# Masked scores get their offset on VectorE instead of POOL, the last turn goes by half tiles, and all step lists are new

### What does this kernel compute?

```python
def attention(q, k, v, mask):                       # layer 0: self (S) and cross (C)
    scores = jnp.einsum('bhqd,bhkd->bhqk', q, k) / jnp.sqrt(jnp.float32(HD))
    scores = scores * mask - 10000.0 * (1.0 - mask)
    return jnp.einsum('bhqk,bhkd->bhqd', jax.nn.softmax(scores, axis=-1), v)
...
qkv = layernorm(x, ln1_s, ln1_b) @ w_qkv + b_qkv
x = x + merge_heads(attention(q, k, v, ltor_mask)) @ w_ao + b_ao
q = layernorm(x, ln2_s, ln2_b) @ w_q + b_q          # k, v from encoder_states @ w_kv + b_kv
x = x + merge_heads(attention(q, k, v, cross_mask)) @ w_co + b_co
x = x + gelu(layernorm(x, ln3_s, ln3_b) @ w1 + b1) @ w2 + b2
...
q, k, v = x @ Wq + bq, enc @ Wk + bk, enc @ Wv + bv  # layer 1 (G): 32 query heads on 8 key heads
scores = jnp.einsum('bkgld,bksd->bkgls', q, k) * scale + mask
x = softmax(scores) @ v @ Wo + bo + x
return (x - mu) * jax.lax.rsqrt(var + 1e-6) * gamma + beta
```

### What was edited?

DVE now adds the offset itself, right after it has multiplied the scores by the mask, and waits for its own first step in between; POOL has no step on the scores left. A step may end in a or b and then covers one 128-token half of its tile. In the last turn most steps of the projections, the layernorms, the MLP and the store are such halves, and the waits name the half that is needed. The lists of all five engines are new, those of the first and middle turns too. The diff, cut:

```diff
 PE_ORDERS = ("""
...
 """, """
-PT1G10 H03 H02 H00 H01 Y00 PO1G1 Y01 Y02 Y03 OP1G XT0 PT1S00 PT1S10 QP0G PO1S1 PO1S0 SC0G0 LN01 OP1S KP1C SC0G1
-KP0S LN12 V0C QP1C QP0S KP0G SC1C0 PT0G11 PT0G10 PT0G01 V0S PT0G00 SC0S0 KP0C V1G PO0G1 PO0G0 PT1C00 PT1C10
-PO1C0 PO1C1 ET1 PT0S10 OP1C PT0S00 PO0S1 PO0S0 OP0G LN13 OP0S H11 H13 H10 H12 Y10 Y11 LN02 Y12 QP0C Y13 SC0C0
-XT1 V1C QP1G LN11 SC1G0 V1S QP1S PT0C00 KP1S SC1G1 PT0C10 V0G PT1G00 PO0C1 SC1S0 PO0C0 KP1G PT1G10 PT1G01 OP0C
-PT1G11 PO1G0 PO1G1 LN03 H02 H01 H03 H00 OP1G PT1S00 Y00 PT1S10 Y01 Y02 Y03 PO1S0 XT0 PO1S1 QP0G SC0G0 OP1S SC0G1
-KP1C V1G LN12 QP1C PT0G01 SC1C0 PT0G00 PT0G11 PT0G10 PO0G1 PO0G0 PT1C00 PT1C10 PO1C0 PO1C1 OP0G OP1C LN13 H10
-H13 H11 H12 Y10 Y11 Y12 Y13 XT1 QP1G SC1G0 PT1G01 SC1G1 PT1G00 PO1G0 PT1G11 PT1G10 PO1G1 OP1G
+H00 H01 H03 PT1G10 Y00 Y01 PO1G1 Y02 Y03 OP1G XT0 PT1S00 QP0G LN01b PT1S10 SC0G0 PO1S0 PO1S1 V0Sb V0C PT0G01
+OP1S QP0Sb SC0G1 PT0G00 LN01a KP1C LN12 QP0Sa QP1C V0Sa SC1C0 KP0Sb KP0Sa KP0C SC0S0a V1G PT0G10 PO0G0 PT1C10
+PT1C00 PO1C1 PO1C0 PT0G11 OP1C SC0S0b PT0S00 PO0G1 PO0S0 KP0G OP0G PT0S10 LN13 OP0Sa PO0S1 H11 H10 H13 OP0Sb H12
+LN02a Y10 QP0Ca Y11 SC0C0a LN02b Y12 Y13 QP0Cb XT1 SC0C0b QP1G PT0C00 LN11b SC1G0 LN11a ET1 PO0C0 V1C V1Sa V1Sb
+OP0Ca KP1Sa PT1G00 PT1G01 SC1G1 PT0C10 QP1Sa V0G QP1Sb KP1Sb PT1G10 SC1S0a LN03a PO0C1 PT1G11 PO1G0 SC1S0b OP0Cb
+KP1G PO1G1 PT1S00 H01a OP1G H02a H00a H03a LN03b PO1S0 H01b Y00a Y01a Y02a Y03a OP1Sa H03b XT0a H00b QP0Ga H02b
+V1G PT1S10 SC0G0 Y00b Y01b Y02b LN12a KP1C Y03b QP1Ca PO1S1 XT0b SC1C0a PT0G00 OP1Sb QP0Gb SC0G1 PT0G01 PT1C00
+PO0G0 PO1C0 LN12b QP1Cb OP1Ca PT0G11 SC1C0b PT0G10 OP0Ga PO0G1 LN13a PT1C10 OP0Gb PO1C1 H10a H13a OP1Cb H12a
+H11a Y10a Y11a LN13b Y12a Y13a H10b XT1a H11b QP1Ga Y10b SC1G0 H12b H13b Y11b Y12b Y13b XT1b QP1Gb PT1G00 SC1G1
+PT1G01 PO1G0 PT1G10 PT1G11 OP1Ga PO1G1 OP1Gb
...
 POOL_ORDERS = ("""
-ST01 ST11 XB1S XB0S SC0S10 SC0S00 ST02 XB0C SC0C10 SC0C00 SC1S00 SC1S10 ST03 XB0M ST12 ST01 XB1C XB0G SC1C00
-SC1C10 SC0S10 SC0S00 ST13 ST04 XB0S XB0C ST02 ST11 XB1M SC0C00 SC0C10 ST03 SC1S10 ST01 XB1G SC1S00 FN0
+ST01 ST11 XB1S XB0S ST01 ST02 XB0C ST03 ST12 XB1C XB0M
 """, """
-XB0M ST14 XB1S XB0G XB1C ST12 SC1C10 SC1C00 SC0S00 SC0S10 ST13 ST04 XB0S ST02 XB0C XB1M ST11 FN0 SC0C00 SC0C10
-ST03 SC1S10 ST01 FN1 XB1G SC1S00
+XB0G ST13 ST04 XB0S ST11 XB1M ST02 FN0 XB0C XB1G ST03 XB0M ST01 XB1S ST14 FN1 ST12 XB1C
 """, """
-XB0M ST14 XB1S XB0G XB1C ST12 SC1C00 SC1C10 SC0S10 SC0S00 ST13 ST04 XB0S ST02 XB0C ST11 FN0 XB1M SC0C00 SC0C10
-ST03 SC1S00 SC1S10 FN1 XB1G XB0M ST14 XB0G XB1S ST12 XB1C SC1C00 SC1C10 ST13 ST04 XB1M FN0 FN1 XB1G ST14 FN1
+XB0G ST13 ST04 XB1M XB0S ST02 ST11 XB0C FN0 XB1G ST03 ST01a XB0M ST01b XB1S ST14 ST12 FN1 XB1C ST13 XB0G XB0S
+ST04 ST11b ST11a ST02a ST02b FN0 XB1M XB0C ST03a XB0M ST03b XB1G XB1S ST14 ST12a ST12b XB1C ST13a XB0G ST04a
+ST13b XB1M ST04b FN1 FN0a XB1G FN0b ST14a FN1a ST14b FN1b
 """)
...
 def parse(word):
+    half = word[-1] if word[-1] in "ab" else ""
+    word = word[:len(word) - len(half)]
     letters = 2 if word[1].isalpha() else 1
-    return (word[:letters], *(int(c) if c.isdigit() else c for c in word[letters:]))
+    return (word[:letters], *(int(c) if c.isdigit() else c for c in word[letters:]), *half)
+
+
+def whole(step):
+
+    return step[:-1] if step[-1] in ("a", "b") else step
+
+
+def halves(step):
+
+    return {"a": (0,), "b": (1,)}.get(step[-1], (0, 1))
 
 
 def program(orders, turns, **before):
...
+    HALVED = {(whole(step), tile) for steps in (PE, DVE, ACTS, POOL, SP) for step, tile in steps if step != whole(step)}
...
-        offset = made("mask_offset_added", POOL, "SC")
+        offset = made("mask_offset_added", [e for e in DVE if e[0][2:3] != ("G",)], "SC")
...
+        def made_for(step, tile, parts):
+
+            return [(*step, "ab"[t]) for t in parts] if (step, tile) in HALVED else [step]
+
+        def wait_for(eng, signal, s, step, tile, parts, *job):
+
+            wait(eng, signal, s, *last_of(signal, s, [(one, tile, *job) for one in made_for(step, tile, parts)]))
...
+        def units_of(step):
+
+            return [unit for unit in PAIRS[step[2:4]] if step[0] != "SC" or unit[0] in halves(step)]
...
-                    wait(sp, finished, s, ("FN", s), tile)
-                    sp.dma_start(o_v[tile * NSTREAM + s], res[s][:]).then_inc(stored[s].sem, 16)
+                    parts = halves(step)
+                    wait_for(sp, finished, s, ("FN", s), tile, parts)
+                    part = slice(parts[0], parts[-1] + 1)
+                    sp.dma_start(o_v[tile * NSTREAM + s][:, part], res[s][:, part]).then_inc(stored[s].sem, 16)
...
-                    wait(sp, offmask, s, "tile", tile)
+                    wait(sp, offset, s, *last_of(offset, s, [(("SC", s, "C", t, k), tile) for t, k in UNITS["C"]]))
...
-                if at == FIRST["POOL SC"]:
+                if at == 2:
                     pool.wait_ge(s_load["mask_s"], 16 * BPS)
-                    pre(pool.tensor_scalar(off_s[:], mask_s[:], -1.0, 10000.0, ALU.add, ALU.mult))
+                    pool.tensor_scalar(off_s[:], mask_s[:], -1.0, 10000.0, ALU.add, ALU.mult).then_inc(s_offset, 1)
...
                     wait(pool, moments, s, step, tile)
-                    pool.tensor_scalar(negm[s][set_][:], mv[s][set_][:, :, 0], -1.0, 0.0, ALU.mult, ALU.add)
-                    link(pool.tensor_scalar(veps[s][set_][:], mv[s][set_][:, :, 1], EPS[n], 1.0, ALU.add, ALU.mult), 0)
-                    link(pool.tensor_tensor(rstd[s][set_][:], veps[s][set_][:], neghalf[:], ALU.pow), 1)
-                    pool.tensor_tensor(shift[s][set_][:], negm[s][set_][:], rstd[s][set_][:],
-                                       ALU.mult).then_inc(scaled[s].sem, 1)
+                    part = slice(halves(step)[0], halves(step)[-1] + 1)
+                    neg, var, one_over, off = (v[s][set_][:, part] for v in (negm, veps, rstd, shift))
+                    pool.tensor_scalar(neg, mv[s][set_][:, part, 0], -1.0, 0.0, ALU.mult, ALU.add)
+                    link(pool.tensor_scalar(var, mv[s][set_][:, part, 1], EPS[n], 1.0, ALU.add, ALU.mult), 0)
+                    link(pool.tensor_tensor(one_over, var, neghalf[:, part], ALU.pow), 1)
+                    pool.tensor_tensor(off, neg, one_over, ALU.mult).then_inc(scaled[s].sem, 1)
...
-                elif kind == "SC":
-                    a, t, k = step[2:]
-                    off = off_s[:, :] if a == "S" else off_c[s][:, t]
-                    if a == "C":
-                        wait(pool, offmask, s, "tile", tile)
-                    wait(pool, masked, s, step, tile)
-                    v = su[s][:, SLOT[a, t, k], :].rearrange("p (h k) -> p h k", k=SEQ)
-                    pool.tensor_tensor(v, v, off.unsqueeze(1).to_broadcast([P, 16, SEQ]),
-                                       ALU.add).then_inc(offset[s].sem, 1)
...
                     if a == "S" and not tile:
                         dve.wait_ge(s_load["mask_s"], 16 * BPS)
-                    wait(dve, scored, s, ("SC", s, a, pair), tile)
+                    wait_for(dve, scored, s, ("SC", s, a, pair), tile, (t,))
                     lo = 256 * half
                     dve.tensor_tensor(su[s][:, SLOT[a, t, k], :].rearrange("p (i h k) -> p i h k", i=4, k=SEQ),
                                       scores[:, :, lo:lo + 256].rearrange("p i (h k) -> p i h k", k=SEQ),
                                       m.unsqueeze(1).unsqueeze(1).to_broadcast([P, 4, 4, SEQ]),
                                       ALU.add if a == "G" else ALU.mult).then_inc(masked[s].sem, 1)
+                    if a == "G":
+                        continue
+                    wait(dve, masked, s, step, tile)
+                    if a == "C":
+                        wait(dve, offmask, s, "tile", tile)
+                    elif not tile:
+                        dve.wait_ge(s_offset, 1)
+                    off = off_s[:, :] if a == "S" else off_c[s][:, t]
+                    v = su[s][:, SLOT[a, t, k], :].rearrange("p (h k) -> p h k", k=SEQ)
+                    dve.tensor_tensor(v, v, off.unsqueeze(1).to_broadcast([P, 16, SEQ]),
+                                      ALU.add).then_inc(offset[s].sem, 1)
...
             def project_cols(step, b, w, src, m0=0, chunks=2):
 
-                s = step[1]
+                s, cols = step[1], columns(halves(step))
                 for m in range(chunks):
                     for k in range(KC):
-                        last = nc.tensor.matmul(b[:, m * TOK:(m + 1) * TOK], w[:, k, (m0 + m) * P:(m0 + m + 1) * P],
-                                                src[:, k, :], start=(k == 0), stop=(k == KC - 1))
+                        last = nc.tensor.matmul(b[:, m * TOK + cols.start:m * TOK + cols.stop],
+                                                w[:, k, (m0 + m) * P:(m0 + m + 1) * P], src[:, k, cols], start=(k == 0), stop=(k == KC - 1))
                 last.then_inc(filled[s].sem, 1)
...
```

(106 more changed lines are left out.)

118 lines of the change are left out of this document (62 added, 56 removed).

### What does the profiler show before the change?

The page is one execution under the profiler, slowest core; times in us unless marked ns, Lnnn a source line. Parts: engine busy times, 40 slices in busy tenths (PEclk is TensorE's granted clock), DMA queues, the critical chain, the costliest instruction groups (busy, mean ns, idle before and its releaser), DMA issues.

```text
span 1000.2 us, 27855 instructions
## 1 busy us (share of the span) xinstructions
PE 917.9 (92%) x12062; PEld 748.4 (75%) x12062; DVE 621.2 (62%) x835; ACT 615.6 (62%) x1346; POOL 367.4 (37%) x447
## 2 busy tenths in 40 slices
PE   5689889999999999999999999999999999997774
PEld 4468667888778878888778878888778778775552
DVE  5453683948485783848475783848575772947333
ACT  3367555857657775857657775857757675754422
POOL 1342143253515255243515245143625245153211
PEclk9799999999999999999999999999999999998887
DMA  9200000010001000020001000020001000010000
GB/s 255 71 14 1 2 8 14 2 36 3 22 2 44 22 3 12 2 65 2 12 2 44 22 3 12 2 64 3 12 1 34 22 3 2 2 30 1 1 22 11
DMA packets 30724, 22.22 MB, mean 22 GB/s; under 512 B 14472, under 2 KB 29835, under 8 KB 30603
## 3 DMA queue, kind: packets, MB, share of 16 engines
q1 hardware_dynamic: 27920, 20.43, 7.0%
q10 hardware_dynamic: 2682, 0.01, 0.2%
HBM read 16.24 MB, written 4.19 MB: 20 GB/s over the span
## 4 chain that ended last, share of the span: by engine, by line
PE 79%; DVE 11%; issue 4%; ACT 3%; POOL 2%; DMA 1%; POOLq 0%; SPq 0%; DVEq 0%; ACTq 0%
PE ring L855 25%; PE ring L1016 11%; PE ring L952 10%; PE ring L1000 8%; PE scores L941 6%; PE ring L921 6%; DVE su L788 3%; PE ring L846 3%; DVE mx L787 3%; PE ring L986 3%; PE ring L971 3%; PE ring L990 2%; PE ring L977 2%; DVE su L778 2%; DVE xr L805 1%
## 5 line engine op out<-in xcount | busy, mean ns | idle before, releaser
L787 DVE TENSOR_REDUCE mx<-su 128x16 f32<-128x1024 f32 x128 | 155.0, 1211 | 61.0 <-POOL su L663 60.6
L556 ACT ACTIVATE su<-ring 128x512 f32<-128x512 f32 x256 | 137.5, 605 | 77.5 <-PE ring L952 77.2
L788 DVE TENSOR_TENSOR su<-su,mx 128x1024 f32<-128x1024 f32 x128 | 175.1, 1368 | 4.4
L952 PE MATMUL ring<-ident,su 128*128 128x128 f32 x1024 | 138.0, 282 | 27.5 <-DVE su L788 26.0
L952 PEld LDWEIGHTS ring<-ident,su 128*128 128x128 f32 x1024 | 118.4, 145 | 50.9 <-DVE su L788 39.1
L642 POOL TENSOR_SCALAR negm<-mv 128x2 f32<-128x2 f32 x64 | 12.3, 192 | 328.5 <-DVE mv L765 326.7
L663 POOL TENSOR_TENSOR su<-su,off_c 128x1024 f32<-128x1024 f32 x32 | 75.0, 2365 | 148.1 <-DVE su L778 148.1
L855 PE MATMUL ring<-zT,w 128*128 128x256 f32 x512 | 116.9, 387 | 2.2 <-ACT zT L518 2.2
L1016 PE MATMUL ring<-w,su 128*128 128x256 f32 x512 | 117.2, 381 | 0.0
L855 PEld LDWEIGHTS ring<-zT,w 128*128 128x128 f32 x512 | 98.1, 194 | 18.0 <-ACT zT L518 4.7
L1016 PEld LDWEIGHTS ring<-w,su 128*128 128x128 f32 x512 | 95.7, 190 | 15.5 <-issue 3.3
(11 more groups left out here) (153 smaller groups left out, 1651.1 us busy)
## 6 DMA issues: line engine op xcount, KB each, us to landing
xin<-in_x SPq DMA_DIRECT2D x16, 256.0 KB, 2.9
ein<-in_ctx SPq DMA_DIRECT2D x16, 256.0 KB, 3.4
out<-res SPq DMA_DIRECT2D x16, 256.0 KB, 2.2
w<-in_L_xattn_w SPq DMA_DIRECT2D x2, 1024.0 KB, 6.5
mask_c<-in_mask_Bx1xSxS_ff SPq DMA_DIRECT2D x16, 64.0 KB, 2.9
mask_g<-in_mask_Bx1xSxS_ff SPq DMA_DIRECT2D x16, 64.0 KB, 3.4
w_qkv<-in_L_xattn_w_qkv SPq DMA_DIRECT2D x1, 768.0 KB, 5.5
w_kv<-in_L_xattn_w_kv SPq DMA_DIRECT2D x1, 512.0 KB, 7.4
```

Source lines behind the costliest of these rows:

```text
L556: nc.scalar.activation(su[s][:, SLOT[step[2:]], n * 512:(n + 1) * 512], bank(step, tile, f"p{n}")[:], ACT.Exp).then_inc(by_act[s].sem, 1)
L787: link(dve.tensor_reduce(top, v, AX.X, ALU.max))
L788: dve.tensor_tensor(v, v, top.unsqueeze(2).to_broadcast([P, 16, SEQ]), ALU.subtract).then_inc(shifted[s].sem, 1)
L952: last = nc.tensor.transpose(b[:, c * P:(c + 1) * P], su[s][:, SLOT[step[2:]], lo:lo + P], ident[:])
```

### What were the times without the change?

| what | value |
|---|---|
| time before, median of 3 runs | 1002.21 us (1001.82 to 1005.66) |
| the profiled execution | 1001.93 us, span 1000.2 us |
| busy, of the span | PE 917.9 us (92%), DVE 621.2 (62%), ACT 615.6 (62%), POOL 367.4 (37%) |
| mean granted clock of PE | 0.977 |
| chain that ended last, by engine | PE 79%, DVE 11%, issue 4%, ACT 3%, POOL 2%, DMA 1% |
| DMA, mean over the span | 22 GB/s |

### What did the forecast say?

TensorE was taken to set the pace from 200 to 850 us, with idle time in the last 150 us; 2 - 15 + 3 - 1 = -11 us gave 991 us, 8 times in 10 between 978 and 1004.

### Faster or slower?

New time over old: 0.9735, so faster.

The changed kernel takes 976.75 us (median of 4 runs, 976.41 to 978.37) against 1003.53 us of the kernel before on the same chip (4 runs, 1001.82 to 1005.66): a ratio of 0.9735, 95% interval 0.971 to 0.976. That is 26.8 us less, and the profiled execution's span fell from 1000.2 to 974.9 us, by 25.3.

The account below looks back on a forecast made before the run.

Parts of the forecast that it names:

- The middle is bound by TensorE, so at most 10 us can be won there.: From 200 to 850 us: TensorE is busy 639.7 of 650 us at full clock, so at most 10 us can be won.
- The offset as a VectorE step costs between 1.22 and 1.37 us, about 80 us in all.: All turns: each offset priced between masking step, 1.22 us, and subtraction, 1.37; 64 of them add about 80 us to VectorE.
- VectorE has the room, so the move costs nothing.: Middle: VectorE rises from 425 to about 480 of 650 us and has room; booked 0, give or take 3 us.
- a longer VectorE queue: Every turn: VectorE's queue holds up transposes by 1 us; with halves bound by weight loads, 1006 us; no chance of its own.
- The start loses 1.4 us a pair, 2 us in all.: First turn: VectorE reaches the maxima 5.0 us after the scores, not 3.6, 1.4 us more a pair; booked 2 us.
- By halves, the last turn wins back 15 of 38.5 us.: Last turn: one half's TensorE work runs under the other half's chain; booked 15 us of the 38.5 us idle.
- 64 split matmuls cost 3 us.: Last turn: some 64 projection matmuls of 256 columns become pairs of 128, 0.042 us more each, about 3 us.
- The feared weight-load bound: Last turn: halves bound by their weight loads add 10 us, not 3; with VectorE's queue, 1006 us; no chance of its own.
- The clock gives back 1 us.: A steadier TensorE may hold a higher clock than the 0.89 granted in the last 150 us: minus 1 us.

### Why the direction was right and the size wrong

The main cause of the 26.8 us is the last turn, that is the last section of the lists. With its new list by half tiles alone, and the offset left on POOL throughout, the kernel took 979.9 us against 1003.0: 23.1 us of the gain. TensorE's idle time after 850 us fell from 38.5 us to 19.6 us in that kernel and to 17.95 us in the changed one. Both the halves and the order that they allow are in this number, and the runs don't part them: the new order joined back into whole tiles took 1035.7 us, but a whole-tile list made for VectorE's offset wasn't tried. Moving the offset and the new lists of the other turns together gave the remaining 3 us, which are within the noise of the runs.

The changed kernel's time lay 1.3 us below the predicted range of 978 to 1004. The steps that failed are two terms of the sum: the idle time that the last turn wins back, put at 15 us, measured 20.6, and the clock, put at 1 us, for which 5.6 us are left. Together they are 10.2 of the 14.3 us by which the sum was short; an expected loss at the start that did not come (1.7 us) and less idle time in the middle (2.4 us) are the rest. The prediction's sum was -11 us. Its terms against the two spans, 1000.2 and 974.9 us:

| term | predicted | measured |
|---|---|---|
| start, idle time of TensorE to 200 us | +2 | +0.3 |
| middle, idle time from 200 to 850 us | 0 (-3 to +3) | -2.4 |
| last turn, idle time | -15 | -20.6 |
| more work from split matmuls | +3 | +3.0 |
| clock, taken as the rest of TensorE's busy time | -1 | -5.6 |
| sum | -11 | -25.3 |

**The middle is bound by TensorE, so at most 10 us can be won there.** Right: it was busy 639.7 of 650 us before and 642.1 after, and a middle turn went from 113.0 to 112.8 us.

**The offset as a VectorE step costs between 1.22 and 1.37 us, about 80 us in all.** Right at the lower end. Half of the offsets of the changed kernel (those of the cross-attention; duration ns least/median/largest), and the subtraction before and after:

```profile
L827 DVE TENSOR_TENSOR su<-su,off_c x32: 1224/1225/1226, 61.5 to 924.8; 128x1024 f32<-128x1024 f32 x32
```

```profile
L788 DVE TENSOR_TENSOR su<-su,mx x128: 1224/1225/2683, 35.7 to 980.6; 128x1024 f32<-128x1024 f32 x128
```

```profile
L835 DVE TENSOR_TENSOR su<-su,mx x128: 1224/1225/1810, 36.2 to 960.0; 128x1024 f32<-128x1024 f32 x128
```

All 64 offsets took 78.4 us. VectorE's busy time rose by 67.8 us only, mainly as the subtractions lost 13.9 us: their median was 1225 ns before as after, but some took up to 2683 ns before. The prediction had the mean of 1368 ns as a price and did not ask why it lay above the median. The subtraction reads two tensors from SBUF. The Trainium skill, page "GPSIMD Engine Reference", section "1. Specifications", has GpSimd share its SBUF interfaces with VectorE, with contention where a VectorE instruction has two SBUF inputs. The trace agrees: of the 128 subtractions before, 23 took over 1.3 us, and every one of them ran beside a step of GpSimd, 21 beside an offset. With the offset moved and nothing else changed only one took so long, and the mean was 1227 ns.

**VectorE has the room, so the move costs nothing.** This step failed as a rule, though the new lists hid it in the changed kernel and its term of the sum hardly shows it. With the offset moved and nothing else changed the kernel took 1019.2 us, 15 us more than before (ratio 1.0152, 1.013 to 1.0174), and each middle turn grew from 113.0 to 116.2 us while VectorE was busy 464 of 650 us. TensorE newly waited for a residual sum and an attention output of VectorE (5.8, 4.1 and 2.8 us in the middle stretch). In one such wait, read from the trace, the residual sum stood behind two masking steps and two offsets. Of four such turns two also held a window of 10 us with a granted clock of 0.83; they took 117 us, the others 115.4. The prediction had a longer VectorE queue only as a rival, at 1 us a turn and for the transposes, where it cost 3.2. Spare time on the average did not show this cost, since each engine's list runs in order. The new lists took the cost back: with them a middle turn took 112.8 us. With the halved last turn in both, the offset on VectorE costs 8.5 us in the old front lists (988.4 against 979.9) and gains 14.1 us in the new ones (976.75 against 990.8). So neither the lists nor the move has a price of its own here.

**The start loses 1.4 us a pair, 2 us in all.** TensorE's idle time to 200 us stayed, 33.5 before and 33.8 after. That the new lists hid the loss is not shown: with the old lists and the offset on VectorE that idle time was 32.2 us, so it shows no loss there either.

**By halves, the last turn wins back 15 of 38.5 us.** The term was mis-sized: it won 20.6, and no row stood behind the share of 15. The forecast mechanism fits, as the 7.3 us that TensorE had waited for a normalised tile are gone, but how much the halves and how much the new order did is not shown. Halving also shortens the drain, the work behind the last matmul. From the last matmul's group to the end of the span the kernel before takes 1000.2 - 990.23 = 9.97 us, the changed kernel 974.9 - 967.73 = 7.17 us:

```profile
988.24 1.99 PE L1000 MATMUL ring<-g_o,cT 128*128 128x256 f32 x8 [1.42 <-DVE cT L795]
990.34 0.69 DVE L805 TENSOR_TENSOR xr<-ring,xb 128x512 f32<-128x512 f32 x1 [2.16 <-PE ring L1000]
996.29 1.26 POOL L654 TENSOR_TENSOR res<-res,beta 128x512 f32<-128x512 f32 x1
```

```profile
966.60 1.13 PE L1060 MATMUL ring<-g_o,cT 128*128 128x256 f32 x4 [1.42 <-DVE cT L842]
967.83 0.43 DVE L853 TENSOR_TENSOR xr<-ring,xb 128x256 f32<-128x256 f32 x1 [1.29 <-PE ring L1060]
971.94 0.72 POOL L697 TENSOR_TENSOR res<-res,beta 128x256 f32<-128x256 f32 x1
```

The steps of the drain run on half the elements, as the other half is already done.

**64 split matmuls cost 3 us.** The number is right by two errors that cancel. A matmul of the source stands as two rows of the trace, so 128 rows were split. They became 256 rows of 33.3 us together (16.4 + 8.3 + 4.3 + 4.3), where 128 full ones would take 30.3 us at the busy time per row of those that were left whole: plus 3.0 us, for twice as many splits as were priced, at 0.023 us each and not 0.042. That the sum came out is luck. The feared weight-load bound, 10 us more, did not appear.

**The clock gives back 1 us.** Too small. TensorE's busy time fell from 917.9 to 915.3 us although the splits added 3.0, so 5.6 us went elsewhere. I put that down to the clock: its mean over the profiled execution rose from 0.977 to 0.99, and the windows of 10 us at 0.66, 0.66 and 0.73 in the last turn before have become 1.00 up to 965 us. It is a remainder, not a measurement by itself, and that the clock is all of it is not shown: with the new last turn alone the same remainder was 2.6 us (busy 918.3 us, mean clock 0.984, in an execution of 983.5 us). The Trainium skill, page "TensorE: Matmul & The Clock Gate", section "What's actually happening", says that the gate has two levels, 1.2 and 2.4 GHz, and that activity releases it; 0.66 is then a mix of the two inside one window. The trace agrees as far as it goes: the low windows stand in the stretch with the idle gaps, and they went when the gaps did.

### What carries over to other kernels?

Where two short streams run out of cover, look at the last turn alone: idle time of TensorE and its granted clock there, in windows of 10 us. Halving the tile for that turn only cost 3.0 us of extra matmul work here and, with an order to match, won 23 us with nothing else changed.

Don't price the move of a step to an engine by that engine's spare time. With in-order lists ask which results stand behind it; here the same move cost 15 us in the old lists and was worth up to 14 us in lists made for it.

### What did the runs show of the hardware?

A VectorE step of two SBUF operands on 128x1024 float32 took 1225 ns in the median in both kernels, and up to 2683 ns in the kernel where POOL ran 64 adds of 2.36 us on tiles of the same size; with those adds gone the largest was 1810 ns and the mean fell from 1368 to 1260 ns in the changed kernel, and 1499 ns and 1227 ns where only the adds were moved. Of the 128 subtractions 23 took over 1.3 us in the kernel before, all beside a POOL step; one did where only the adds were moved. The masking step, which takes its scores from PSUM, kept its mean (1219 and 1220 ns).

A float32 matmul with 128 moving columns occupied TensorE for 0.128 us a row of the trace (16.4 us / 128), one with 256 columns for 0.225 us (101.0 us / 448): splitting the moving operand of this group in two cost 14% of its time.

The granted clock fell inside the middle turns too where only the offset was moved: two windows of 10 us, in which TensorE was busy 8.1 and 8.2 us, show 0.83, and the turns that hold them took 117 us and not 115.4.
